# Refined attention: where two batches of exponentials stand on ScalarE, and when the next tile's scores may begin

## The chip, the cores and the metric

One core of a Trainium2 chip runs the whole program in one launch. The metric is the device time of that core in microseconds (us), as the median of several executions. The kernel before the change was timed three times.

## What is computed

The program is two transformer-like layers on two batches of 1024 tokens of 128 features, all float32: modulation, attention, mixture of experts, and the same again. The change lies in the attention of the second layer, 16 heads of 64 features. For every pair of a query and a key it refines the scores of all heads by a small network over the heads:

```python
scores = jnp.einsum('bhid,bhjd->bhij', q, k) * scale
...
kerple = -p * jnp.log1p(a * dist[None])
...
hdn = jax.nn.gelu(jnp.dot(combined, w1) + b1, approximate=False)
refined = jnp.dot(hdn, w2) + b2
...
scores = scores + kerple[None] + refined
scores = jnp.where(causal[None, None], scores, -jnp.inf)
weights = jax.nn.softmax(scores, axis=-1)
out = jnp.einsum('bhij,bhjd->bhid', weights, v)
return jnp.dot(out, w_o)
```

`combined` is the 16 scores and the 16 kerple biases of one pair; w1 is 32x32 and w2 32x16.

## The kernel before

The stage is `refined_attention` (L1310), called once per batch from L1858. A batch has 8 tiles of 128 queries. Tile k of the plan is the query tile `TILES[k]`; by the causal mask it has 4, 5, 3, 6, 2, 7, 1 and 8 blocks of 128 keys for k = 0 to 7. Its scores lie in one SBUF buffer, `arena` (`rows` in the code), as 16 groups (g) of 8 queries by 16 heads on the partitions and the keys along the row. Even tiles lie at the left end of the row and odd tiles at the right end, so that two neighbours are there at once, and tile k must be done before tile k+2 takes its place (tile 7's first block of keys lies left of what tile 5 used).

All engines walk one list of steps, which a planner in plain Python makes (`steps`, `ends`, `turns`, `value_blocks`, `o_at`, `y_at`, L1354 to L1397). Each engine has its own program, in which the work of step m stands before that of step m+1, and semaphores join them. A tile passes through these kinds of work:

- S, scores (PE L1458): one entry of scores, two matmuls of up to 512 keys. VectorE scales them out of PSUM (L1606, into `stage` or, every other time, `xT`), and SyncE's queue spreads them by DMA into `arena` (L1446).
- H, hidden (PE L1472): the first product of the small network for a group of queries. VectorE adds a table (L1626), ScalarE takes the Gelu (L1541).
- R, refine (PE L1482): the second product, four steps (`LAG`) later. VectorE adds it to the scores and takes maxima (L1636); GpSimd adds the bias before that (L1586).
- Exponentials (ScalarE L1545), some groups of a tile at once: `ends` maps the step of the last unit of such a batch to (tile, first group, last group). They stand at step `last + LAG + 1`, and where Gelu came before, a table load of ScalarE comes first. VectorE inverts the sums (L1654) and normalizes (L1658), from step `last + behind[k]` on.
- T, a turn (PE L1497): up to four 128x128 transposes of one group into one of three PSUM banks, which ScalarE copies back over `arena` (L1553).
- V, values (PE L1507): per block of 128 keys, 32 matmul instructions in the profile, all at a tile's end, three blocks a step. Then ScalarE (L1560) and VectorE (L1664) copy the result out, PE projects it (Y, L1516), and VectorE adds it to X (L1670, L1673).

In a step PE does H, S, R, V, T, Y in that order; ScalarE does the Gelu, the copies of turns, the exponentials, the heads' copy. The last exponentials of a small tile (tile 4 with 2 blocks, tile 6 with 1) fall among the turns of the older, larger tile (3 and 5).

The entries of tile k+1 may enter the steps as soon as step `o_at[k-1]` has passed, which is the step of the last value block of tile k-1 (`open_entries`, L1364). SyncE waits in the same way for all of that tile's values before the first entry's DMA:

```python
if j == entry0[k] and k >= 2:
    sp.wait_ge(pv_made, k - 1)
```

The "opening" of a tile is, in what follows, the stretch from the last turns of the tile two before it to its first H. H of a tile waits for four entries to land.

## Time and profile before

| what | us |
|---|---|
| runs shown: median of 3 (lowest to highest) | 2711.45 (2704.52 to 2715.64) |
| the profiled execution, own time | 2715.14 |
| its span, from first to last instruction | 2713.2 |
| refined attention, batch 0: first S to last Y | 996.9 to 1695.0 |
| refined attention, batch 1 | 1774.9 to 2471.6 |
| PE busy in the span | 2339.5 |
| ScalarE busy in the span | 1293.5 |

`[4.02 <-ACT arena L1553]` behind a row says that the engine was idle for 4.02 us just before it, and that the instructions of ScalarE's line 1553 ended that.

### The profile page before, as it was taken

To read this page: it belongs to the slowest core of one execution; us is meant where nothing else is said; L and a number is where in the kernel's file an instruction comes from. 1 tells how busy PE (TensorE), PEld (TensorE's weight loads), DVE (VectorE), ACT (ScalarE), POOL (GpSimd) and SP (SyncE) were. 2 spreads that over 40 slices of the span, in tenths; PEclk is the share of its full clock that TensorE was granted. 3 is DMA by queue.
4 is the path that set the end of the run, shared out by engine and by line. 5 is a ranking of instruction groups with operands and counts; after the bars stand their busy time and mean duration, and the time that the engine had idled before them with its cause. 6 is when DMAs were issued, how large, how long until landed. Compare 5 with 4: busy or idle time off the path is not lost. (4 is left out here: it accounts for less than half of the span.)

```text
span 2713.2 us, 33889 instructions
## 1 busy us (share of the span) xinstructions
PE 2339.5 (86%) x11509; PEld 1123.0 (41%) x11509; DVE 1748.1 (64%) x3310; ACT 1293.5 (48%) x2028; POOL 549.8 (20%) x727
## 2 busy tenths in 40 slices
PE   5999989999769379989889798879989788887998
PEld 3433344333358243444443435424444444325433
DVE  5677766776631557756648374567758465574798
ACT  3655546554334136655626445436746456273221
POOL 0000000000042443323214032533314132141000
PEclk9999999999879689999899899989989898997999
DMA  3000000000062223222121120232122120301443
GB/s 100 18 1 1 1 0 0 1 1 1 23 204 70 63 81 87 60 59 66 34 80 53 45 76 1 73 97 67 51 67 67 42 75 18 96 25 61 97 93 78
DMA packets 134956, 144.79 MB, mean 53 GB/s; under 512 B 28625, under 2 KB 106097, under 8 KB 132337
## 3 DMA queue, kind: packets, MB, share of 16 engines
q1 hardware_dynamic: 132752, 138.59, 18.8%
q0 software_dynamic: 2048, 4.20, 0.5%
q8 instruction: 89, 1.46, 0.2%
q14 instruction: 67, 0.54, 0.1%
HBM read 50.85 MB, written 20.59 MB: 26 GB/s over the span
## 5 line engine op out<-in xcount | busy, mean ns | idle before, releaser
L1541 ACT ACTIVATE work<-work 128x1024 f32<-128x1024 f32 (+24 forms) x304 | 281.1, 932 | 458.3 <-DVE work L1626 456.8
L1586 POOL TENSOR_TENSOR arena<-arena,score_tab 128x512 f32<-128x512 f32 (+27 forms) x384 | 363.1, 948 | 583.5 <-PE ps L1472 583.4
L1626 DVE TENSOR_TENSOR work<-ps,hid_tab 128x512 f32<-128x512 f32 (+30 forms) x768 | 352.8, 510 | 190.0 <-PE ps L1472 187.3
L569 ACT ACTIVATE ca_p<-ca_s,exp_shift 128x1024 f32<-128x1024 f32 x256 | 271.7, 1111 | 250.9 <-PE ca_s L512 250.8
L1472 PE MATMUL ps<-arena,kron 64*128 64x512 f32 (+24 forms) x1216 | 320.5, 607 | 76.8 <-DMA arena<-xT 70.7
L1482 PE MATMUL ps<-work,kron 128*64 128x512 f32 (+24 forms) x1216 | 306.9, 583 | 50.1 <-DVE mx L1636 41.5
L1458 PE MATMUL ps<-kT,qs 128*128 128x512 f32 (+7 forms) x768 | 293.8, 509 | 12.4 <-DVE qs L1615 5.3
L581 DVE TENSOR_TENSOR ca_acc<-ca_acc,ca_p 128x1024 f32<-128x1024 f32 x192 | 233.1, 1214 | 72.1 <-ACT ca_p L569 65.1
L512 PE MATMUL ca_s<-qT,kT 64*128 64x512 f32 x1024 | 258.7, 624 | 4.0 <-PEq L66 3.6
L523 PE MATMUL ca_o<-ca_p,V 128*64 128x512 f32 x1024 | 247.5, 605 | 0.0
L1497 PE MATMUL ps<-ident,arena 128*128 128x128 f32 x1152 | 206.7, 306 | 37.5 <-ACT arena L1553 23.6
L1497 PEld LDWEIGHTS ps<-ident,arena 128*128 128x128 f32 x1152 | 144.4, 154 | 218.2 <-issue 169.0
L1636 DVE CUSTOM_DVE_ANT_0 arena<-ps,arena 128x512 f32<-128x512 f32 (+27 forms) x384 | 190.3, 511 | 41.8 <-PE ps L1482 40.7
L1553 ACT ACTIVATE arena<-ps 128x512 f32<-128x512 f32 (+3 forms) x384 | 172.8, 483 | 92.4 <-PE ps L1497 91.5
L1458 PEld LDWEIGHTS ps<-kT,qs 128*128 128x128 f32 x768 | 134.2, 203 | 124.8 <-issue 76.2
L1545 ACT ACTIVATE arena<-arena,nmax 128x576 f32<-128x576 f32 (+47 forms) x256 | 183.0, 717 | 0.5
L1472 PEld LDWEIGHTS ps<-arena,kron 64*128 64x128 f32 x1216 | 97.0, 194 | 186.0 <-issue 131.6
L230 POOL TENSOR_TENSOR ln_v<-ln_v,expo 128x8 f32<-128x8 f32 x8 | 13.0, 1642 | 792.5 <-DVE ln_v L214 792.5
L1482 PEld LDWEIGHTS ps<-work,kron 128*64 128x64 f32 x1216 | 64.0, 139 | 244.3 <-issue 155.8
L512 PEld LDWEIGHTS ca_s<-qT,kT 64*128 64x128 f32 x1024 | 89.8, 189 | 168.2 <-issue 88.9
L1606 DVE TENSOR_SCALAR stage<-ps 128x1024 f32<-128x1024 f32 (+7 forms) x96 | 87.5, 912 | 92.6 <-issue 59.1
L1507 PE MATMUL ps<-arena,V 128*64 128x128 f32 x2304 | 135.1, 280 | 10.9 <-ACT arena L1553 10.9
(257 smaller groups left out, 2997.0 us busy)
## 6 DMA issues: line engine op xcount, KB each, us to landing
arena<-stage SPq DMA_DIRECT2D x80, 256.0 KB, 3.5
arena<-xT SPq DMA_DIRECT2D x80, 256.0 KB, 3.5
wb<-expert_weights SPq DMA_DIRECT2D x32, 512.0 KB, 6.4
queries<-arena SPq DMA_DIRECT2D x16, 512.0 KB, 3.5
stage<-queries SPq DMA_DIRECT2D x14, 512.0 KB, 4.5
arena<-stage SPq DMA_DIRECT2D x16, 224.0 KB, 3.1
arena<-xT SPq DMA_DIRECT2D x16, 224.0 KB, 3.1
second_weights<-second SPq DMA_DIRECT2D x1, 3472.0 KB, 15.0
```

The lines of the kernel that those rows point to most:

```text
L512: last = nc.tensor.matmul(S[n % 2][:, s * BANK:(s + 1) * BANK], kT[r, a, kb * P:(kb + 1) * P], qT[r, a, half * BANK:(half + 1) * BANK], st ...
L523: last = nc.tensor.matmul(O[g % 2][DH * s:DH * s + DH, :], V[:, kb, 2 * a + s, :], probs[n % RING][:, s * BANK:(s + 1) * BANK], start=(kb ...
L569: nc.scalar.activation(probs[n % RING][:, :], S[n % 2][:, :], ACT.Exp, bias=room[:, a:a + 1]).then_inc(exp_made, 1)
L581: nc.vector.tensor_tensor(acc[g % 2][:, :], before[:, :], probs[n % RING][:, :], op=ALU.add).then_inc(acc_step, 1)
L1458: last = nc.tensor.matmul(hp(m, x)[:, 0:w], qs[:, a, f, :], kT[:, a, at:at + w], start=True, stop=True)
L1472: last = nc.tensor.matmul(hp(m, a)[:, 0:groups * w].rearrange("p (g w) -> p g w", g=groups), kron1[half, :], F(n)[half, :, :], start=True, ...
L1482: last = nc.tensor.matmul(rp[64 * a:64 * a + 64, 0:w], kron2[:, 0:64], hs(n)[:, a * BANK:a * BANK + w], start=True, stop=True)
L1497: last = nc.tensor.transpose(z(t)[:, (c - c0) * P:(c - c0 + 1) * P], rows[:, g, at:at + P], ident[:, :])
L1541: nc.scalar.activation(h2, h2, ACT.Gelu).then_inc(gelu_made, 1)
L1586: last = nc.gpsimd.tensor_tensor(f, f, score_tab[:, start:start + w], op=ALU.add)
L1626: last = nc.vector.tensor_tensor(hs(n)[:, a * BANK + i * w:a * BANK + i * w + w], hp(m, a)[:, i * w:i * w + w], hid_tab[:, start:start + w ...
L1636: last = nc.vector.tensor_tensor_reduce(out=f, in0=rp[:, i * w:i * w + w], in1=f, scale=1.0, scalar=2 * NEG, op0=ALU.add, op1=ALU.max, acc ...
```

## The change

Two things change, in the planner and in the waits that go with it.

A batch of exponentials whose step would come before the older tile's last turn is held back (`held`) to that turn's step; within a step ScalarE's copies of turns stand ahead of exponentials. VectorE's inversion and normalization of that batch move by as many steps. In the plan this falls on two batches of each `refined_attention`: the first of tile 4 (from step 141 to step 143, next to the second at 144) and the only one of tile 6 (from step 211 to step 221).

Entries of a new tile may enter as soon as the value blocks of the tile two before that lie under *their* keys are done (`freed_by`, `may_add`), in place of all its blocks; those of the second half of the heads (f = 1) come after the projection. The values now add 1 to `pv_made` for each block, and all waits on it count blocks.

The steps from tile 5's opening on come 1 step earlier, and from tile 7's opening on 3 steps earlier, since steps with neither S nor H fall out; those hold no work of their own.

```diff
--- before.py
+++ after.py
@@ -1351,7 +1351,7 @@
     behind = [LAG + (4 if length[k] > BANK else 5 if length[k] > P else 6) for k in range(NT)]
 
 
-    steps, unit_step, ends, turns, value_blocks, o_at, y_at = [], [], {}, [], [], [], []
+    steps, unit_step, ends, held, turns, value_blocks, o_at, y_at = [], [], {}, {}, [], [], [], []
     entry = 0
     entry_step = []
 
@@ -1361,31 +1361,49 @@
         entry_step.append(len(steps) - 1)
         entry += 1
 
-    def open_entries(k):
-
-        if entry and entry == entry0[k + 1] and entry < J and len(steps) < entry_step[-1] + 7:
-            return entry
-        return entry0[min(k + 2, NT)] if k < 1 or len(steps) > o_at[k - 1] else entry0[k + 1]
+    def blocks_to(k):
+        return sum(i + 1 for i in TILES[:k])
+
+    def freed_by(j):
+
+        K, f, at, w, pair = entries[j]
+        lo, hi = base[K] + at, base[K] + at + w
+        return max([jb for jb in range(TILES[K - 2] + 1) if base[K - 2] + jb * P < hi and base[K - 2] + (jb + 1) * P > lo], default=-1)
+
+    def may_add(k):
+
+        if entry == J or entries[entry][0] > k + 1:
+            return False
+        K, f = entries[entry][0:2]
+        if entry and entry == entry0[K] and len(steps) < entry_step[-1] + 7:
+            return False
+        if K < 2:
+            return True
+        if f:
+            return len(steps) > y_at[K - 2]
+        return len(steps) > max([step for step, kk, jb in value_blocks if kk == K - 2 and jb <= freed_by(entry)], default=-1)
 
     for k in range(NT):
         for n in of_tile[k]:
             while entry <= needs[n]:
-                if entry < open_entries(k - 1 if entries[entry][0] == k else k):
+                if may_add(k):
                     add_entry()
                 else:
                     steps.append(None)
             steps.append(("H", n))
             unit_step.append(len(steps) - 1)
-            if entry < open_entries(k):
+            if may_add(k):
                 add_entry()
         begin = y_at[-1] + 1 if k else 0
+        turned = turns[-1][0] if k else -1
         lo = 0
         for size in sizes[k]:
             hi = lo + size
             last = unit_step[max(n for n in of_tile[k] if units[n][1] < hi)]
             ends[last] = (k, lo, hi)
             rate = 2 if hi == NG else 1
-            begin = max(begin, last + behind[k] + 2)
+            held[last] = max(0, turned - last - LAG)
+            begin = max(begin, last + held[last] + behind[k] + 2)
             pieces = [(k, g, c) for g in range(lo, hi) for c in range(0, length[k] // P, 4)]
             turns += [(begin + i // rate, *x) for i, x in enumerate(pieces)]
             begin = turns[-1][0] + 1
@@ -1437,8 +1455,8 @@
                     sp.wait_ge(f_in[0], 32 * (j // 2))
                     sp.dma_start(stage[0][:, :].rearrange("p (a q) -> p a q", q=P),
                                  q_dram[:, :, TILES[k] * P:(TILES[k] + 1) * P]).then_inc(q_in, 16)
-                if j == entry0[k] and k >= 2:
-                    sp.wait_ge(pv_made, k - 1)
+                if k >= 2 and (j == entry0[k] or freed_by(j) > freed_by(j - 1)):
+                    sp.wait_ge(pv_made, blocks_to(k - 2) + freed_by(j) + 1)
                 if f and k >= 2 and entries[j - 1][1] == 0:
                     sp.wait_ge(y_made, k - 1)
                 sp.wait_ge(hp_read, 2 * (place[entry_step[j]] + 1))
@@ -1507,8 +1525,7 @@
                     last = nc.tensor.matmul(O(j // 4)[DH * (h % 2):DH * (h % 2) + DH, (j % 4) * P:(j % 4 + 1) * P],
                                             V[:, jb, h, :], rows[:, :, at + QR * h:at + QR * (h + 1)],
                                             start=(jb == 0 and j % 4 == 0), stop=(jb == blocks - 1), skip_group_check=True)
-                if jb == blocks - 1:
-                    last.then_inc(pv_made, 1)
+                last.then_inc(pv_made, 1)
 
             def project(k):
                 pe.wait_ge(oT_out, 2 * k + 2)
@@ -1554,7 +1571,7 @@
                                      z(t)[:, 0:blocks * P].rearrange("p (c r h) -> p c h r", h=H, r=QR), ACT.Copy).then_inc(z_out, 1)
 
             def heads_out(k):
-                act.wait_ge(pv_made, k + 1)
+                act.wait_ge(pv_made, blocks_to(k + 1))
                 if k:
                     act.wait_ge(y_made, k)
                 nc.scalar.activation(oT(k)[:, 0:4, :], O(0).rearrange("p (j q) -> p j q", q=P), ACT.Copy).then_inc(oT_out, 1)
@@ -1565,10 +1582,10 @@
                 for t in range(len(turns)):
                     if turns[t][0] == m:
                         transposed_out(t)
-                if m - LAG - 1 in ends:
-                    k, lo, hi = ends[m - LAG - 1]
-                    for g in range(lo, hi):
-                        exponential(k, g)
+                for last, (k, lo, hi) in ends.items():
+                    if last + LAG + 1 + held[last] == m:
+                        for g in range(lo, hi):
+                            exponential(k, g)
                 if m in o_at:
                     heads_out(o_at.index(m))
 
@@ -1658,7 +1675,7 @@
                 nc.vector.tensor_scalar(row(k, g), row(k, g), esum[:, k % 2, g:g + 1], None, op0=ALU.mult).then_inc(p_normed, 1)
 
             def heads_out(k):
-                dve.wait_ge(pv_made, k + 1)
+                dve.wait_ge(pv_made, blocks_to(k + 1))
                 if k:
                     dve.wait_ge(y_made, k)
                 nc.vector.tensor_copy(oT(k)[:, 4:8, :], O(1).rearrange("p (j q) -> p j q", q=P)).then_inc(oT_out, 1)
@@ -1685,7 +1702,7 @@
                         maxima(m - LAG)
                 for part in range(2):
                     for last, (k, lo, hi) in ends.items():
-                        if last + behind[k] + part == m:
+                        if last + held[last] + behind[k] + part == m:
                             middle = (lo + hi + 1) // 2
                             if part == 0:
                                 invert(k, lo, hi)
```

Three places show what moves. The names are those of the buffers: `arena` the scores, `esum` their sums, `nmax` the negative maxima, `ps` PSUM, `qs` and `kT` queries and keys, `work` the hidden layer, `stage` and `xT` the scaled scores on their way out.

First ScalarE at tile 5's opening. Rows `arena<-ps` are copies of tile 3's turns, rows `arena,esum<-arena,nmax` the exponentials of tile 4. Before:

```order
L1553 ACTIVATE arena<-ps 128x512
L1553 ACTIVATE arena<-ps 128x256
L1545 ACT_TABLE_LOAD
L1545 ACTIVATE arena,esum<-arena,nmax 128x144 x2
L1545 ACTIVATE arena,esum<-arena,nmax 128x160 x2
L1545 ACTIVATE arena,esum<-arena,nmax 128x176 x2
L1545 ACTIVATE arena,esum<-arena,nmax 128x192 x2
L1545 ACTIVATE arena,esum<-arena,nmax 128x208 x2
L1553 ACTIVATE arena<-ps 128x512
L1553 ACTIVATE arena<-ps 128x256
L1545 ACTIVATE arena,esum<-arena,nmax 128x224 x2
```

With the change:

```order
L1570 ACTIVATE arena<-ps 128x512
L1570 ACTIVATE arena<-ps 128x256
L1570 ACTIVATE arena<-ps 128x512
L1570 ACTIVATE arena<-ps 128x256
L1562 ACT_TABLE_LOAD
L1562 ACTIVATE arena,esum<-arena,nmax 128x144 x2
L1562 ACTIVATE arena,esum<-arena,nmax 128x160 x2
L1562 ACTIVATE arena,esum<-arena,nmax 128x176 x2
L1562 ACTIVATE arena,esum<-arena,nmax 128x192 x2
L1562 ACTIVATE arena,esum<-arena,nmax 128x208 x2
L1562 ACTIVATE arena,esum<-arena,nmax 128x224 x2
L1562 ACTIVATE arena,esum<-arena,nmax 128x240 x2
```

The table load and ten exponentials stood ahead of the copies of tile 3's last two turns; now all sixteen stand behind them. At tile 7's opening the sixteen exponentials of tile 6 stood in the same way ahead of the copies of tile 5's last thirteen turns, and now stand behind them.

Second PE at tile 7's opening: `ident` rows are turns, `V` rows values of tile 5, `kT,qs` scores of tile 7, `w_out` the projection of tile 5, the `kron_10` row the first H of tile 7. Before:

```order
L1497 MATMUL ps<-ident,arena 128x128 x52
L1507 MATMUL ps<-arena,V 64x128 x112
L1458 MATMUL ps<-kT,qs 128x512 x2
L1516 MATMUL ps<-w_out,arena 128x128 x8
L1458 MATMUL ps<-kT,qs 128x512 x2
L1497 MATMUL ps<-ident,arena 128x128 x2
L1458 MATMUL ps<-kT,qs 128x512 x2
L1497 MATMUL ps<-ident,arena 128x128 x2
L1458 MATMUL ps<-kT,qs 128x512 x2
L1497 MATMUL ps<-ident,arena 128x128 x2
L1472 MATMUL ps<-arena,kron_10 128x512 x2
```

With the change:

```order
L1515 MATMUL ps<-ident,arena 128x128 x52
L1525 MATMUL ps<-arena,V 64x128 x48
L1476 MATMUL ps<-kT,qs 128x512 x2
L1525 MATMUL ps<-arena,V 64x128 x48
L1476 MATMUL ps<-kT,qs 128x512 x2
L1525 MATMUL ps<-arena,V 64x128 x16
L1476 MATMUL ps<-kT,qs 128x512 x2
L1533 MATMUL ps<-w_out,arena 128x128 x8
L1476 MATMUL ps<-kT,qs 128x512 x2
L1490 MATMUL ps<-arena,kron_10 128x512 x2
L1515 MATMUL ps<-ident,arena 128x128 x2
L1476 MATMUL ps<-kT,qs 128x448 x2
```

Two of the four entries of scores now stand between value blocks, the third behind the last block and the fourth behind the projection. The three pairs of tile 6's turns that stood among the scores stand behind the first H. At tile 5's opening the first entry now stands in the middle of tile 3's value blocks, the second ahead of the projection, and two stay behind it.

Third VectorE at tile 5's opening, from the second entry's scaling on: `stage<-ps` and `xT<-ps` scale scores out, `arena<-arena,esum` normalizes tile 4, `yg` and `X` add tile 3's result. Before:

```order
L1606 TENSOR_SCALAR xT<-ps 128x1024
L1670 TENSOR_TENSOR yg<-ps,gate 128x128
L1673 TENSOR_TENSOR X<-X,yg 128x128
L1654 RECIPROCAL esum<-esum 128x6
L1658 TENSOR_SCALAR arena<-arena,esum 128x224 x2
L1658 TENSOR_SCALAR arena<-arena,esum 128x240
L1606 TENSOR_SCALAR stage<-ps 128x1024
L1658 TENSOR_SCALAR arena<-arena,esum 128x240
L1658 TENSOR_SCALAR arena<-arena,esum 128x256 x2
L1606 TENSOR_SCALAR xT<-ps 128x1024
```

With the change:

```order
L1623 TENSOR_SCALAR stage<-ps 128x1024
L1687 TENSOR_TENSOR yg<-ps,gate 128x128
L1690 TENSOR_TENSOR X<-X,yg 128x128
L1671 RECIPROCAL esum<-esum 128x6
L1675 TENSOR_SCALAR arena<-arena,esum 128x224 x2
L1675 TENSOR_SCALAR arena<-arena,esum 128x240
L1675 TENSOR_SCALAR arena<-arena,esum 128x176
L1675 TENSOR_SCALAR arena<-arena,esum 128x192 x2
L1675 TENSOR_SCALAR arena<-arena,esum 128x208 x2
L1623 TENSOR_SCALAR xT<-ps 128x1024
```

Between the scaling of the third entry and that of the fourth there were three normalizations; now there are eight, the reciprocal and the addition of tile 3's result. Of the ten normalizations of tile 4 that before came during tile 3's values, five stand here and five between the scaling of the second entry and that of the third.

## Rows read from the trace of the kernel before

**Rows 1.** The page, busy time of each engine (share of the span) and instructions.
```profile
PE 2339.5 (86%) x11509; PEld 1123.0 (41%) x11509; DVE 1748.1 (64%) x3310; ACT 1293.5 (48%) x2028; POOL 549.8 (20%) x727
```

**Rows 2.** Waits of PE, batch 0: waiter, releaser, us in total, times, longest.
```profile
PE ps L1497 <- ACT arena L1553: 11.0, 5, 5.4
PE ps L1507 <- ACT arena L1553: 5.5, 3, 4.0
```

**Rows 3.** Timeline, PE, batch 0, 1343 to 1395 us: start, length, operation, [idle before].
```profile
1343.80 1.08 PE L1482 MATMUL ps<-work,kron 128*64 128x512 f32 x4
1348.90 13.36 PE L1507 MATMUL ps<-arena,V 128*64 128x128 f32 x192 [4.02 <-ACT arena L1553]
...
1364.01 1.95 PE L1516 MATMUL ps<-w_out,arena 128*128 128x128 f32 x16
...
1371.52 1.88 PE L1458 MATMUL ps<-kT,qs 128*128 128x512 f32 x4
...
1379.34 2.08 PE L1472 MATMUL ps<-arena,kron 64*128 64x512 f32 x4 [5.72 <-DMA arena<-xT]
...
1393.32 0.44 PE L1497 MATMUL ps<-ident,arena 128*128 128x128 f32 x2
```

**Rows 4.** Timeline, ACT, batch 0, 1342 to 1349 us.
```profile
1342.45 1.28 ACT L1545 ACT_TABLE_LOAD   x1
1343.75 0.41 ACT L1545 ACTIVATE arena<-arena,nmax 128x144 f32<-128x144 f32 x1
...
1348.01 0.84 ACT L1553 ACTIVATE arena<-ps 128x512 f32<-128x512 f32 x2
```

**Rows 5.** Timeline, PE, batch 0, 1511 to 1577 us.
```profile
1511.02 6.16 PE L1497 MATMUL ps<-ident,arena 128*128 128x128 f32 x35 [5.36 <-ACT arena L1553]
1517.87 12.45 PE L1507 MATMUL ps<-arena,V 128*64 128x128 f32 x224 [0.69 <-ACT arena L1553]
...
1547.61 2.08 PE L1472 MATMUL ps<-arena,kron 64*128 64x512 f32 x4 [5.68 <-DMA arena<-xT]
...
1564.85 1.97 PE L1507 MATMUL ps<-arena,V 128*64 128x128 f32 x32
1570.08 1.68 PE L1472 MATMUL ps<-arena,kron 64*128 64x392 f32 x4 [3.27 <-DMA arena<-xT]
...
1573.59 3.31 PE L1516 MATMUL ps<-w_out,arena 128*128 128x128 f32 x16
```

**Rows 6.** Timeline, ACT, batch 0, from 1504 us: the first exponential of tile 6.
```profile
1504.89 0.31 ACT L1545 ACTIVATE arena<-arena,nmax 128x32 f32<-128x32 f32 x1
```

**Rows 7.** Timeline, PE, batch 1, the same two places.
```profile
2126.92 13.46 PE L1507 MATMUL ps<-arena,V 128*64 128x128 f32 x192 [4.07 <-ACT arena L1553]
...
2288.29 6.54 PE L1497 MATMUL ps<-ident,arena 128*128 128x128 f32 x35 [5.37 <-ACT arena L1553]
```

**Rows 8.** Timeline, DVE, batch 0, 1350 to 1375 us.
```profile
1350.95 1.25 DVE L1658 TENSOR_SCALAR arena<-arena,esum 128x176 f32<-128x176 f32 x5
...
1369.66 0.84 DVE L1658 TENSOR_SCALAR arena<-arena,esum 128x224 f32<-128x224 f32 x3
...
1373.50 1.23 DVE L1606 TENSOR_SCALAR xT<-ps 128x1024 f32<-128x1024 f32 x1
```

**Rows 9.** Windows: stretch, length, PE, PEld, DVE, ACT, POOL busy (x), PEclk, DMA, GB/s.
```profile
1348.90:1354.40 5.50, 5.50 (x52) 5.50 (x54) 3.23 (x11) 2.82 (x12) 0.00 (x0) 0.50 0.02 4
...
1511.00:1514.80 3.80, 3.78 (x18) 3.80 (x19) 3.77 (x18) 2.91 (x6) 0.00 (x0) 0.50 0.02 4
1514.80:1517.20 2.40, 2.37 (x19) 1.78 (x17) 0.23 (x1) 2.15 (x5) 0.00 (x0) 1.00 0.00 0
1517.90:1530.20 12.30, 12.30 (x224) 12.18 (x224) 0.00 (x0) 0.00 (x0) 0.00 (x0) 1.00 0.01 3
```

**Rows 10.** Timeline, PE, batch 0, 1204 to 1215 us: the opening of tile 3.
```profile
1204.08 0.85 PE L1482 MATMUL ps<-work,kron 128*64 128x376 f32 x4
...
1212.74 2.08 PE L1472 MATMUL ps<-arena,kron 64*128 64x512 f32 x4 [5.28 <-DMA arena<-xT]
```

## The prediction

> **What bounds the kernel now.** I first read the busy time of each engine: PE is the busiest, at 86% of the span, and ScalarE has half of that [rows 1]. So an exponential on ScalarE costs time only where PE waits for ScalarE. The waits of PE in one batch show two such places: turns wait 11.0 us in all for ScalarE's copies of earlier turns, values 5.5 us, and nearly half of the first and most of the second is one single wait each (5.4 and 4.0 us) [rows 2]. PE's timeline then shows where. At tile 5's opening PE has finished R at 1344.88 and stands still for 4.02 us until the values of tile 3 start at 1348.90 [rows 3]. ScalarE's timeline says why: in that gap it loads a table and does ten exponentials of tile 4, and the last two copies of tile 3 come only at 1348.01 [rows 4]. At tile 7's opening the same happens among the turns: PE waits 5.36 us [rows 5] while the sixteen exponentials of tile 6 run, the first at 1504.89 [rows 6]. Batch 1 repeats both, with 4.07 and 5.37 us [rows 7].
>
> The other large waits of an opening are not ScalarE's. The first H waits 5.72 us (tile 5) or 5.68 us (tile 7) for the DMA of the fourth entry of scores [rows 3, 5]. From the end of that entry's matmuls, 1371.52 + 1.88 = 1373.40, to H at 1379.34 are 5.9 us: VectorE's scaling, 1.23 us [rows 8], and 4.6 us of transfer. I call this the tail; it stays.
>
> **Tile 5's opening.** The copies now go ahead of the table load, so the values start when R ends: 4.02 us off. The values then also run faster. After the wait the granted clock was 0.50, and 52 matmuls took 5.50 us, 0.106 us each; at 1.00, 224 took 12.30 us, 0.055 each [rows 9]. Before the wait PE had been working, so I expect the clock to stay up. The 192 matmuls took 13.36 us [rows 3] and would take 192 x 0.0556 = 10.67: 2.7 us off. (The 0.0556 is 12.45 us over 224 [rows 5].) The bound below is that they start slowly anyhow: 0.
>
> The exponentials are not free of followers. They now end about 1344.2 + 1.28 + 4.26 (the ten, 1343.75 to 1348.01 [rows 4]) + six at 0.5 = 1353; VectorE's normalizations wait for them, but stand behind the second entry's scaling, at about 1359. That cover of 6 us is enough.
>
> The scores: before, from the start of the values to H were 1379.34 - 1348.90 = 30.44 us, 27.75 without the slow clock. With the change PE's row is values, four scores and the projection, without the wait for tile 3's addition among them: 10.67 + 4 x 1.88 + 1.95 = 20.1 [rows 3], then the tail of 5.9. But eight normalizations now stand between the scaling of the third entry and of the fourth, 0.84 + 1.25 us [rows 8], and with the scaling itself (1.23) that is 3.3 us against the 1.88 that PE gives between the two ends. With the reciprocal and tile 3's addition I take 2.0 us of delay; the bounds are 1.4 and 2.4. That makes 20.1 + 5.9 + 2.0 = 28.0, and the opening by key blocks loses 0.3 us here: two entries come earlier, the fourth does not, and it is the fourth that H waits for.
>
> Behind that, tile 4's turns come one or two steps later relative to tile 5. Three of them that filled waits now stand where PE has no gap: 3 x 0.44 = 1.3 us [rows 3]. Sum for batch 0: 4.0 + 2.7 - 0.3 - 1.3 = 5.1 us off. In batch 1 the wait is 4.07 and the values 13.46 us [rows 7]: 5.2 us.
>
> **Tile 7's opening.** The wait of 5.36 us goes [rows 5]. The 35 transposes behind it took 6.16 us because the clock had fallen: 18 in 3.80 us at 0.50, 19 in 2.40 us at 1.00 [rows 9]. All at the faster rate are 35 x 0.126 = 4.4: 1.7 us off (bound below: 0). From the start of the values to H: before 29.74 us; now 12.45 + 4 x 1.88 + 1.95 + 5.9 = 27.8, since no wait for the addition of tile 5's result is left among the scores and VectorE's eight normalizations fit beside the projection. That is 1.9 us off. Back on the path come two pairs of tile 6's turns, 0.9 us, and tile 6's values: before, these 32 matmuls, 1.97 us, ran while PE waited for the entry that H needs at 1570.08 [rows 5]; now they stand behind that H. So that wait grows from 3.27 to about 5 us, and 2.0 us are lost. Sum for batch 0: 5.4 + 1.7 + 1.9 - 0.9 - 2.0 = 6.1 us; in batch 1, with 5.37 us and 6.54 us [rows 7], 6.5.
>
> The longer wait can also leave the clock down for longer. The projection behind it took 3.31 us at the low clock [rows 5], 1.95 at the high one [rows 3]: I take 1.3 us once, and bound it by 0 and four times that.
>
> **Tile 3's opening.** Two of its four entries enter earlier, but the row ahead of the fourth holds the same work less one R of 0.85 us [rows 10], and VectorE's scaling of the second entry now holds up an R for about as long. I take 0, within 1 us either way a batch. The added semaphore steps of the values, the extra waits of SyncE's queue (each long satisfied when its entry is scaled) and the three empty steps I cost at nothing: no engine works in them.
>
> **The sum:** 5.1 + 5.2 + 6.1 + 6.5 - 1.3 = 21.6, say 22 us. The profiled execution took 2715.1 us, so 2693; it lies 3.7 us above the median of the runs shown, so the forecast against that median is 2711.5 - 22 = 2689.5, which I give as 2690. Every engine runs a fixed program, so nothing later absorbs the gain. About 0.5%, 13.6 us, is what a measurement of this kernel can tell from no change. Taking the slow starts of the values and turns as not cured in half of the places gives 18, the tile 3 bounds add 2 either way, so the forecast's own range is 2685 to 2697.
>
> **Rivals.** One is that what comes back on the path costs more: at both openings turns, values and normalizations now share the row with H and R, and each gap that they make costs. If every one of these returns is double (0.3 + 1.3 in tile 5, 0.9 + 2.0 in tile 7, 4.5 us a batch) and the clock takes its 1.3 us in all four openings, 22 - 9 - 3.9 = 9 us remain: 2702. For it: PE's row there is dense, and turns there do wait for copies behind a Gelu. Against it: the counts are exact. Chance 0.17.
>
> The second is about the clock of the turns. Rows first: between 1511.02 and 1517.18 PE did transposes alone, and the granted clock went from 0.50 to 1.00 at 1514.8, in the midst of them [rows 5, 9]. The Trainium skill, "TensorE: Matmul & The Clock Gate", Part 4 on transposes, says that transposes do not count as work to the clock, so that the full clock does not engage for them; by that rule the clock would fall in the 4.4 us of turns that now follow without a break. The trace disagrees with it here. If transposes alone did lose the clock, the 35 would take 35 x 0.211 = 7.4 us in place of 4.4, and the values behind them would lose 2.7 us: 5.7 a batch, 11 in all, and 11 of the 22 us remain: 2701. Chance 0.06.
>
> The third is the clock of the values, and ends on the other side. Scores now stand between value blocks, and the values no longer follow a steady stretch. If the values of tiles 3 and 5 all ran at the low clock, 416 matmuls a batch x (0.106 - 0.055) = 21 us, 42 in both: 20 us slower, 2732. It ends slower than before from half of the 832 matmuls on. For it: the values of tile 3 do start at 0.50. Against it: that start follows a wait of 4 us, and both runs of values reach 1.00 and stay there [rows 9]. Chance 0.04.
>
> That the change does not do what it says has a part in the sum already: the fourth entry gains nothing from opening by key blocks.
>
> **How the numbers follow.** Forecast 0.73, the others 0.17, 0.06 and 0.04. The bound of faster by over 0.5% is 2698: nearly all of the forecast and a little of the first two rivals lie below, 0.75. The rest of them is within 0.5%: 0.21. Slower is the third: 0.04. The range holds the forecast's own, both rivals at 2701 and 2702 in part, and 5 us at the lower end for a clock that falls less often elsewhere too: 2680 to 2703.
>
> **What would show it.** Right: no wait of 4 us before tile 3's values and no wait of 5 us among tile 5's turns; those values in 10.7 us with PEclk at 1.00; from the values' start to H 28 us at both; the wait at tile 7's fifth entry of scores grown to 5 us; normalizations ahead of the fourth scaling at tile 5, and its H still waiting 5 us or more. Wrong: new waits of PE for turns' copies behind H, a PEclk of 0.50 over the values, or a gain that differs between the batches by more than 3 us.

## The result, and the profile after

The changed kernel takes **2685.60 us** (median of 4 runs, 2682.57 to 2686.59), the kernel before in the same series 2713.11 us (4 runs, 2704.52 to 2715.64): 27.5 us less by the medians. The ratio, 0.9905 with a 95% interval of 0.9883 to 0.9927, makes it 26 us, as does the 2711.45 us that the forecast started from. The forecast was 22 us less, 2690 us, with a range of 2680 to 2703. The profiled execution took 2685.06 us, with a span of 2683.2 against 2713.2 us before.

The page of the changed kernel, busy times:

```profile
PE 2328.0 (87%) x11509; PEld 1109.1 (41%) x11509; DVE 1749.7 (65%) x3310; ACT 1292.0 (48%) x2028; POOL 549.3 (20%) x727
```

The instructions are as many as before [rows 1]. Only PE's busy time moves, by 11.5 us: the same matmuls, more of them at the full clock. The rest of the 30 us is waiting that has gone. PE's waits in batch 0 (waiter, releaser: us in total, times, longest):

```profile
PE ps L1490 <- DMA arena<-xT: 37.9, 8, 7.3
...
PE ps L1515 <- ACT arena L1570: 6.0, 4, 2.5
```

Turns (L1515) now wait 6.0 us for ScalarE's copies, where it was 11.0 with one wait of 5.4 [rows 2], and the values' wait of 4.0 us is gone. Apart from the one long wait the turns' waits are about as before: 5.6 us in four then, 6.0 us in four now. The H's (L1490) wait for their scores, and that is the largest wait of the stage, as it was before (35.9 us in eight).

ScalarE at tile 5's opening (start, length, operation):

```profile
1343.76 0.87 ACT L1570 ACTIVATE arena<-ps 128x512 f32<-128x512 f32 x2 [0.98 <-PE ps L1515]
1344.65 1.28 ACT L1562 ACT_TABLE_LOAD   x1
...
1352.60 0.49 ACT L1562 ACTIVATE arena<-arena,nmax 128x256 f32<-128x256 f32 x1
```

The copies come first, the table load and all sixteen exponentials behind them, to 1353. PE at the same place:

```profile
1344.07 1.08 PE L1500 MATMUL ps<-work,kron 128*64 128x512 f32 x4
1344.95 5.44 PE L1525 MATMUL ps<-arena,V 128*64 128x128 f32 x96
1350.32 1.98 PE L1476 MATMUL ps<-kT,qs 128*128 128x512 f32 x4
1352.23 5.46 PE L1525 MATMUL ps<-arena,V 128*64 128x128 f32 x96
1357.62 1.98 PE L1476 MATMUL ps<-kT,qs 128*128 128x512 f32 x4
...
1361.23 3.60 PE L1476 MATMUL ps<-kT,qs 128*128 128x512 f32 x8
...
1372.49 2.08 PE L1490 MATMUL ps<-arena,kron 64*128 64x512 f32 x4 [7.31 <-DMA arena<-xT]
...
1392.77 1.25 PE L1490 MATMUL ps<-arena,kron 64*128 64x264 f32 x4 [4.25 <-DMA arena<-xT]
```

The values start as R ends, without the wait of 4.02 us, and two times 96 take 10.9 us in place of 13.36 [rows 3]. From R to the tile's first H there is no gap but one, and that one has grown: 7.31 us for the fourth entry's transfer, 5.72 before.

PE at tile 7's opening:

```profile
1496.71 7.50 PE L1515 MATMUL ps<-ident,arena 128*128 128x128 f32 x52
1504.90 5.46 PE L1525 MATMUL ps<-arena,V 128*64 128x128 f32 x96 [0.69 <-ACT arena L1570]
...
1532.50 2.08 PE L1490 MATMUL ps<-arena,kron 64*128 64x512 f32 x4 [5.60 <-DMA arena<-xT]
...
1534.99 2.12 PE L1476 MATMUL ps<-kT,qs 128*128 128x448 f32 x4
...
1554.96 1.68 PE L1490 MATMUL ps<-arena,kron 64*128 64x392 f32 x4 [4.95 <-DMA arena<-xT]
...
1562.81 1.92 PE L1525 MATMUL ps<-arena,V 128*64 128x128 f32 x32
```

All 52 transposes run in one piece, where a wait of 5.36 us cut them and the 35 behind it took 6.16 us [rows 5]. Tile 6's values (1562.81) now stand behind the fifth H, whose wait has grown from 3.27 to 4.95 us.

Windows over these places (stretch, length, PE busy, PEclk, DMA share, GB/s):

```profile
1344.95:1350.30 5.35, 5.35 (x98) 1.00 0.02 3
1497.40:1500.80 3.40, 3.39 (x26) 0.86 0.00 0
1500.80:1504.20 3.40, 3.40 (x28) 1.00 0.01 2
...
1555.00:1562.00 7.00, 7.00 (x18) 0.66 0.01 2
```

Tile 3's values run at 1.00 from their first matmul, where they started at 0.50 [rows 9], and the transposes end at 1.00. Behind each remaining stall the clock is still down (0.66 after the one of 4.95 us).

Where the time went, from the starts of PE's instructions in both traces (batch 0 / batch 1, us; batch 1 in the same way as batch 0). The stage is refined attention, first S to last Y:

| from … to … | before | after | change | forecast |
|---|---|---|---|---|
| tile 4's last H … tile 3's first value | 19.92 / 20.04 | 15.77 / 15.72 | -4.2 / -4.3 | -4.0 / -4.1 |
| … tile 5's first H | 30.44 / 30.48 | 27.54 / 27.79 | -2.9 / -2.7 | -2.4 |
| … its ninth H | 40.87 / 40.97 | 42.00 / 41.55 | +1.1 / +0.6 | +1.3 |
| tile 6's last H … tile 5's first value | 28.22 / 27.79 | 21.13 / 21.11 | -7.1 / -6.7 | -7.1 / -7.5 |
| … tile 7's first H | 29.74 / 29.75 | 27.60 / 27.60 | -2.1 / -2.2 | -1.9 |
| … its fifth H | 22.47 / 22.81 | 22.46 / 22.49 | 0 / -0.3 | +0.9 |
| … its ninth H | 19.51 / 18.05 | 20.64 / 20.60 | +1.1 / +2.6 | +2.0 |
| rest of the stage | | | -0.4 / -1.5 | 0 |
| stage | 698.0 / 696.7 | 683.6 / 682.2 | -14.4 / -14.5 | -11.2 / -11.7 |

The two stages give 28.9 of the 30.0 us; 1.1 lie outside them, where nothing was changed.

### The profile page after: what moved, and what is told of

Same layout as the page of the kernel before. It is cut to its first block and busy times, and to the rows that moved or that the text cites. A ratio compares the mean times of both kernels' runs of the same rounds, so it can differ in the third digit from the quotient of the medians.

```text
span 2683.2 us, 33901 instructions
## 1 busy us (share of the span) xinstructions
PE 2328.0 (87%) x11509; PEld 1109.1 (41%) x11509; DVE 1749.7 (65%) x3310; ACT 1292.0 (48%) x2028; POOL 549.3 (20%) x727
## 5 line engine op out<-in xcount | busy, mean ns | idle before, releaser
L1490 PE MATMUL ps<-arena,kron 64*128 64x512 f32 (+24 forms) x1216 | 320.5, 607 | 84.3 <-DMA arena<-xT 75.6
L1515 PEld LDWEIGHTS ps<-ident,arena 128*128 128x128 f32 x1152 | 138.9, 151 | 202.6 <-issue 150.8
L1515 PE MATMUL ps<-ident,arena 128*128 128x128 f32 x1152 | 202.8, 301 | 19.3 <-ACT arena L1570 12.1
L1653 DVE CUSTOM_DVE_ANT_0 arena<-ps,arena 128x512 f32<-128x512 f32 (+27 forms) x384 | 189.9, 510 | 42.3 <-PE ps L1500 40.9
L1490 PEld LDWEIGHTS ps<-arena,kron 64*128 64x128 f32 x1216 | 96.8, 193 | 192.4 <-issue 138.4
```

What stands on the lines that cost most here:

```text
L1490: last = nc.tensor.matmul(hp(m, a)[:, 0:groups * w].rearrange("p (g w) -> p g w", g=groups), kron1[half, :], F(n)[half, :, :], start=True, ...
L1515: last = nc.tensor.transpose(z(t)[:, (c - c0) * P:(c - c0 + 1) * P], rows[:, g, at:at + P], ident[:, :])
L1653: last = nc.vector.tensor_tensor_reduce(out=f, in0=rp[:, i * w:i * w + w], in1=f, scale=1.0, scalar=2 * NEG, op0=ALU.add, op1=ALU.max, acc ...
```

## Experiments

All eight compute the whole stage. The first four ran on one chip (before: 2711.74 us, median of 17 runs), the other four on another (before: 2707.51 us, 8 runs); each ratio is against the kernel before on its own chip.

| kernel | median us (runs) | ratio, 95% interval |
|---|---|---|
| only the exponentials held | 2685.78 (6) | 0.9904, 0.9884 to 0.9925 |
| only the opening by key blocks | 2713.58 (12) | 1.001, 1.000 to 1.002 |
| change, tile 4's normalizations earlier | 2682.38 (4) | 0.9897, 0.9878 to 0.9916 |
| that, scores between the values | 2657.45 (5) | 0.9798, 0.9780 to 0.9815 |
| only tile 4's exponentials held | 2695.21 (5) | 0.9951, 0.9935 to 0.9967 |
| change, tile 4's exponentials later still | 2684.04 (4) | 0.9925, 0.9900 to 0.9950 |
| scores between, tile 3's entries in pairs | 2632.59 (4) | 0.9735, 0.9710 to 0.9761 |
| scores between, tile 6's turns three a step | 2654.18 (4) | 0.9806, 0.9789 to 0.9823 |

**Which half does it.** My theory was that the held exponentials bring everything and that the opening by key blocks brings nothing, since the first H waits for the fourth entry, which it does not move. The rival was that both are needed: the held batch empties a place that the early scores then fill.

The hold alone keeps `held` and puts back the former rule for entries, with its wait:

```diff
-                if may_add(k):
+                if entry < open_entries(k - 1 if entries[entry][0] == k else k):
...
-                if k >= 2 and (j == entry0[k] or freed_by(j) > freed_by(j - 1)):
-                    sp.wait_ge(pv_made, blocks_to(k - 2) + freed_by(j) + 1)
+                if j == entry0[k] and k >= 2:
+                    sp.wait_ge(pv_made, blocks_to(k - 1))
```

> The exponentials are held as in the change, but the next tile's scores open only after all values, by the old rule. Theory A (the gain is ScalarE's order and the TensorE clock that it keeps up; opening by key blocks adds about nothing): no wait of PE before tile 3's values or among tile 5's turns, the values of tile 3 in 10.7 us, from the values' start to H about 26.5 us at tile 5 and 27.5 us at tile 7 (the scores no longer wait for the addition of the older tile's result), tile 6's values behind the H that they covered. About 13 to 14 us off a batch, 26 to 28 in all: 2685 to 2688 where before is 2713, within 4 us of the change. Theory B (opening by key blocks carries a real part of the 28): 14 to 20 us off, 2693 to 2699.

Measured: 0.9904, the change's own gain, and 683.6 and 685.6 us for the two stages. Its PE timeline at tile 5's opening:

```profile
1347.19 10.68 PE L1512 MATMUL ps<-arena,V 128*64 128x128 f32 x192
...
1365.20 1.88 PE L1463 MATMUL ps<-kT,qs 128*128 128x512 f32 x4
...
1374.97 2.08 PE L1477 MATMUL ps<-arena,kron 64*128 64x512 f32 x4 [7.67 <-DMA arena<-xT]
```

No wait before the values, and 27.78 us from them to H. I had expected 26.5: all four scores behind the values should leave VectorE time for the normalizations. They stand ahead of the third and fourth scaling here too, and the H is no earlier than in the change (27.54). At tile 7 I had expected 27.5, and it was 29.04 and 29.38, where the change has 27.60. VectorE's timeline shows why: eight normalizations of tile 6 stand ahead of the third scaling, and the fourth waits 1.17 us more for the transfer that still reads its buffer.

```profile
1525.10 1.59 DVE L1662 TENSOR_SCALAR arena<-arena,esum 128x96 f32<-128x96 f32 x8
1526.60 1.22 DVE L1610 TENSOR_SCALAR stage<-ps 128x1024 f32<-128x1024 f32 x1
1528.99 1.23 DVE L1610 TENSOR_SCALAR xT<-ps 128x1024 f32<-128x1024 f32 x1 [1.17 <-DMA arena<-xT]
```

So on top of the hold the early scores do save some 1.5 us a batch there, which is too little for the two ratios to show.

The opening alone takes the hold out:

```diff
-            held[last] = max(0, turned - last - LAG)
+            held[last] = 0
```

> The scores open by key blocks as in the change, but no batch of exponentials is held. Theory A: the waits of 4 and 5.4 us stay, tile 3's values start at the low clock and take about 13.4 us, from the values' start to H 29.6 us at tile 5 (before 30.4) and 27.7 us at tile 7 (before 29.7), and the turns and values that come back on the path take that again: within 4 us of the kernel before, either way. Theory B: 8 to 14 us off, 2699 to 2705.

Measured: 1.001. Both waits stay, as its PE timeline shows:

```profile
1348.85 8.23 PE L1525 MATMUL ps<-arena,V 128*64 128x128 f32 x96 [4.08 <-ACT arena L1570]
...
1379.20 2.08 PE L1490 MATMUL ps<-arena,kron 64*128 64x512 f32 x4 [5.39 <-DMA arena<-xT]
```

From the values to H it takes 30.35 us, as before the change (30.44), though two entries now stand among and right behind the values. At tile 7 the opening does bring H forward by 2.1 us (27.63 in place of 29.74), and by the ninth H that is given back: 22.56 + 21.10 us against 22.47 + 19.51 in batch 0, 43.7 against 40.9 in batch 1. The rival falls: the halves don't need each other, and one of them does all that the times can show.

**Half a hold.** On the kernel with the hold alone, only tile 4's batch is held:

```diff
-            held[last] = max(0, turned - last - LAG)
+            held[last] = max(0, turned - last - LAG) if k == 4 else 0
```

> Only the first batch of tile 4's exponentials is held; tile 6's stay where they were, and the scores open by the old rule. Theory A (each hold frees its own place, independently): the wait of 4 us before tile 3's values is gone and their slow start with it, about 6 us a batch in tile 5's opening; the wait of 5.4 us among tile 5's turns stays as it was. 12 us off before's 2712: 2700. Rival (the holds add up only together, or the clock at tile 5 is lost again): 2706 or more.

Measured: 0.9951, 12.3 us less, as expected. Tile 7's wait is back in the trace, the clock behind it too (timeline, then a window over the first half of the same transposes with all engines' busy times ahead of PEclk):

```profile
1503.36 6.62 PE L1502 MATMUL ps<-ident,arena 128*128 128x128 f32 x35 [5.37 <-ACT arena L1557]
```
```profile
1503.36:1506.80 3.44, 3.44 (x17) 3.44 (x17) 3.41 (x18) 2.58 (x6) 0.00 (x0) 0.50 0.00 0
```

Each opening goes by its own batch. From tile 4's last H to tile 3's first value are 15.8 us, as with the hold alone (15.7); from tile 6's last H to tile 5's first value are 27.9 us, as before (28.2 and 27.8; 20.4 with the hold alone). So tile 4's batch brings about half of the gain. The other half falls to tile 6's batch by difference; it was not held alone, so that the shares add up is not shown by the times.

**The normalizations ahead of the fourth scaling.** The forecast took 2.0 us for them. In VectorE's timeline of the changed kernel they are plain:

```profile
1363.21 1.23 DVE L1623 TENSOR_SCALAR stage<-ps 128x1024 f32<-128x1024 f32 x1 [0.85 <-issue]
1364.35 0.28 DVE L1687 TENSOR_TENSOR yg<-ps,gate 128x128 f32<-128x128 f32 x1
...
1365.09 1.99 DVE L1675 TENSOR_SCALAR arena<-arena,esum 128x224 f32<-128x224 f32 x8
1366.99 1.22 DVE L1623 TENSOR_SCALAR xT<-ps 128x1024 f32<-128x1024 f32 x1
```

PE's matmuls of the third and fourth entry end at 1361.23 + 3.60 = 1364.83; the scaling of the fourth starts at 1366.99. To test that this delay is on the path, the normalizations of tiles with two blocks come two steps earlier:

```diff
-                        if last + held[last] + behind[k] + part == m:
+                        if last + held[last] + behind[k] + part - (2 if length[k] == 2 * P else 0) == m:
```

> The change, but VectorE normalizes the two-block tile 4 two steps earlier, while the values of tile 3 run, so that nothing but the addition of tile 3's result stands ahead of the fourth entry's scaling. Theory A (the fourth entry sets the first H, and the eight normalizations delay it): its scaling starts under 0.3 us after its matmuls end instead of 2.2 us, tile 5's first H comes 2 us earlier in each batch, 4 us in all: about 2681 where the change is at 2685. Rival (the transfer of the third entry or its queue sets H): H does not move, 2685.

Measured: 0.9897, by the ratios 2 us below the change, and the two intervals overlap by most of their width. The trace is sharper. VectorE:

```profile
1362.40 0.29 DVE L1690 TENSOR_TENSOR X<-X,yg 128x128 f32<-128x128 f32 x1
1362.97 1.22 DVE L1623 TENSOR_SCALAR xT<-ps 128x1024 f32<-128x1024 f32 x1 [0.27 <-DMA arena<-xT]
```

The fourth scaling follows the addition at once, and from the values to H it is 26.0 us in both batches, 1.5 and 1.8 us less than in the change. So the delay in VectorE's row was on the path, for the most part; the rest of the 2 us went into a slower last transfer (4.5 us from the end of the fourth scaling to H, 4.3 in the change).

The opposite edit moves tile 4's exponentials four steps further back, so that VectorE must wait for them:

```diff
-                    if last + LAG + 1 + held[last] == m:
+                    if last + LAG + 1 + held[last] + (4 if length[k] == 2 * P else 0) == m:
```

> The change, but the sixteen exponentials of tile 4 stand four steps later still, behind the heads' copy, so that the cover of some 6 us between their end and VectorE's first normalization is gone. Theory A (VectorE waits in order, and the scaling of scores stands behind that wait): the reciprocal waits about 3 us for the tenth exponential, the third and fourth scalings of scores come late, and tile 5's first H is about 2.3 us later than in the change in each batch: 2690 where the change is 2685.6. Rival (VectorE has room to spare there): 2686.

The wait came where it was expected, in VectorE's timeline:

```profile
1363.96 0.22 DVE L1671 RECIPROCAL esum<-esum 128x10 f32<-128x10 f32 x1 [3.18 <-ACT arena L1562]
...
1369.07 1.22 DVE L1623 TENSOR_SCALAR xT<-ps 128x1024 f32<-128x1024 f32 x1
```

H came 29.76 and 30.02 us behind the values, 2.2 us later than in the change. The total can't confirm it: 0.9925 against 0.9905 is some 5 us, but the intervals overlap, and the two stages took 683.1 and 681.4 us, no more than the change's. What hid the loss in this execution can be shown in part. From tile 5's ninth H to tile 6's last H the program is the same in all kernels here but the three with the scores between the values. Here are its windows in the two batches of the kernel with the early normalizations (PE alone):

```profile
1410.39:1478.12 67.73, 63.16 (x314) 1.00 0.22 59
2167.61:2236.89 69.28, 64.72 (x313) 0.98 0.21 58
```

The same instructions took 1.55 us more in batch 1, all of it PE's own time at a clock that fell for a while. In the change both batches had the longer time (69.28 and 69.23), with the late exponentials both the shorter (67.72); over all kernels with that program it was 67.7 to 70.0. An edit of 2 us can be lost in that, so the place itself was the reading to go by.

**Scores between the values.** What is left at both openings is the wait of 7.3 and 5.6 us for the fourth entry. Theory: it is there because two of the four entries' matmuls and all of the last tail come behind the last value, and it goes when the entries stand among the values from the start. Rival: VectorE's scaling and SyncE's queue are the limit, and the wait only moves. On the kernel with the early normalizations, for tiles 3 and 5:

```diff
-        blocks = [(begin + 2 + jb // 3, k, jb) for jb in range(length[k] // P)]
+        joint = k in (3, 5)
+        blocks = [(begin + 2 + (jb // 3 if not joint else 0 if jb < 3 else min(jb - 1, 4)), k, jb) for jb in range(length[k] // P)]
...
-        y_at.append(o_at[-1] + 1)
+        y_at.append(o_at[-1] + (0 if joint else 1))
```

VectorE adds the result of such a tile in the same step, behind its copy of the heads.

> As e3, and the last three value blocks of tile 3 and the last four of tile 5 stand between and behind the second to the fourth entry of scores, one a step, with the projection and the addition of the result in the step of the last block. All four entries need only the first three blocks of keys. Theory A: the fourth entry's transfer of 4.6 us now runs beside value blocks and the projection, so the wait before the first H falls from 7.3 us (tile 5) and 5.6 us (tile 7) to 1 to 2 us, and from the values' start to H are 22 to 23 us in place of 27.6: 9 to 11 us off a batch against the change, about 2665. Rival (the transfers slow down when all four come close together, or VectorE falls behind): a wait of 3 us or more stays, 2675 to 2680.

Measured: 0.9798, 28 us below the change, where I had expected 20, and 25 us below the kernel that it is built on. Its PE timeline:

```profile
1342.01 5.44 PE L1526 MATMUL ps<-arena,V 128*64 128x128 f32 x96
1347.37 3.70 PE L1477 MATMUL ps<-kT,qs 128*128 128x512 f32 x8
...
1361.55 2.05 PE L1534 MATMUL ps<-w_out,arena 128*128 128x128 f32 x16 [0.95 <-DVE arena L1682]
1365.17 1.13 PE L1491 MATMUL ps<-arena,kron 64*128 64x512 f32 x4 [1.57 <-DMA arena<-xT]
...
1382.47 1.25 PE L1491 MATMUL ps<-arena,kron 64*128 64x264 f32 x4 [4.31 <-DMA arena<-xT]
```

H's wait is 1.57 us and the values reach H in 23.16 us (22.28 in batch 1); at tile 7 no wait is left, 23.14 us. The part I had not priced is behind H: its four matmuls took 1.13 us, not 2.08, and tile 5's first to fifth H 17.30 us, not 20.28. The windows over these two stretches, of the change and then of this kernel (all engines' busy times ahead of PEclk):

```profile
1372.49:1392.77 20.28, 16.04 (x56) 7.40 (x57) 9.67 (x16) 6.75 (x12) 5.10 (x4) 0.84 0.23 65
```
```profile
1365.17:1382.47 17.30, 12.99 (x56) 6.17 (x57) 9.66 (x16) 6.63 (x12) 5.09 (x4) 0.94 0.27 76
```

The same 56 matmuls take 3.05 us less, by the clock alone. In the kernel that this one is built on they took 19.02 and 19.75 us, here 17.30 and 17.08. So the stall cost its own length and some 2 to 3 us more behind it.

**The next two stalls**, both on top of that kernel. Tile 3's opening has the same shape: an H that waits 4.55 us for its fourth entry. One more entry is let in behind an H there, so that tile 3's first entries enter two at a time:

```diff
             if may_add(k):
                 add_entry()
+            if entry < J and entries[entry][0:3] == (3, 0, 0) and k == 2 and may_add(k):
+                add_entry()
```

> As e4_scores_between (2657.5), and at tile 3's opening the first four entries of scores enter two at a time, so that the fourth stands one H earlier. Theory A (the fourth entry sets the first H there too): from the end of the fourth entry to H stay 5.6 to 6 us, but tile 3's first H comes about 2 us earlier in each batch: 2653 or 2654. Rival (VectorE, which also serves tile 2's last units there, becomes the bound): no change, 2657.

Measured: 0.9735, the fastest kernel. By the ratios that is 17 us below the one that it is built on, by the spans of the two profiled executions 24 us, where I had expected some 4. The PE timeline of tile 3's first and fifth H, of the kernel with the scores between and then of this one:

```profile
1212.23 2.08 PE L1491 MATMUL ps<-arena,kron 64*128 64x512 f32 x4 [4.55 <-DMA arena<-xT]
...
1232.50 0.76 PE L1491 MATMUL ps<-arena,kron 64*128 64x288 f32 x4 [2.48 <-DMA arena<-xT]
```
```profile
1209.28 2.08 PE L1493 MATMUL ps<-arena,kron 64*128 64x512 f32 x4 [2.10 <-DMA arena<-stage]
...
1225.82 0.76 PE L1493 MATMUL ps<-arena,kron 64*128 64x288 f32 x4
```

The first wait fell by 2.45 us, near what was expected. The second, 2.48 us at the fifth H, which I had not priced, went as well, since the later entries also stand one H earlier: the eighth, which the fifth H waits for, is in PE's row behind the third H and no longer behind the fourth. First to fifth H took 16.5 and 15.4 us in place of 20.3 and 19.9. Another 2 to 5 us came off up to tile 4's last H (90.1 and 91.5 us in place of 95.4 and 93.7). The causes of that part were not taken apart, and part of it can be chance: with one and the same program that stretch took 92.1 to 96.6 us in the other changed kernels.

The other lets tile 6's turns go three a step and its values one step earlier, to bring them back ahead of the fifth H:

```diff
-            rate = 2 if hi == NG else 1
+            rate = 3 if length[k] == P else 2 if hi == NG else 1
...
-        blocks = [(begin + 2 + (jb // 3 ...
+        blocks = [(begin + (1 if length[k] == P else 2) + (jb // 3 ...
```

> As e4_scores_between, with tile 6's turns three a step, so that its values stand ahead of the H that waits for tile 7's eighth entry, as they did before the change. Theory A (these values lost their cover, 1.9 us a batch): the wait at that H falls from 4.9 to about 3 us and up to 2 us a batch come back, less what the denser turns wait for ScalarE's copies: 2654 to 2657. Rival (the copies behind the Gelu stop PE at every third turn): 2658 or more.

Measured: 0.9806 against 0.9798, nothing that the intervals can tell. The trace shows the term: the values stand ahead of the fifth H again, whose wait is 3.28 us, and fifth to ninth H take 18.2 us in place of 20.6; first to fifth took 0.5 us more, the turns' price. So the loss of about 2 us a batch that the forecast put on these values is real, and in the trace it can be had back; the time does not show it.

## Why the prediction was right, and where its sizes were off

**The two waits** went as forecast: table load and exponentials stood ahead of copies that PE needed. By the experiments the hold is the cause: alone it brings the whole gain, and tile 4's batch brings its half without tile 6's.

**The clock behind them** came back in full, as forecast: tile 3's values at 1.00, and tile 5's last turns with nothing of the 0.50 that followed the wait. This settles both rivals on the clock. The values did not lose it to the scores between them. As to the turns, PE did nothing but transposes from 1497.40 to 1504.20, and the granted clock was 0.86 in the first half and 1.00 in the second. The Trainium skill, "TensorE: Matmul & The Clock Gate", Part 4 on transposes, says that the full clock does not engage for them; these rows show otherwise, and the measurement decides.

**From the values to H** the forecast had 28.0 and 27.8 us, and 27.54 / 27.79 and 27.60 were measured. The delay of 2.0 us by the normalizations was 1364.83 to 1366.99, 2.16 us. H came slightly earlier all the same, since the last transfer was shorter: from the end of the fourth scaling, 1366.99 + 1.22, to H are 4.28 us, against 4.6. In the change SyncE issues the third entry 3.8 us ahead of the fourth, and the fourth lands 3.3 us after its issue (median). Before, and with the hold alone, the third was issued 1.9 us ahead, and the fourth took 3.7 us. So I take it that the two transfers hinder each other less.

**What comes back on the path** was the step that was mis-sized. The forecast charged 1.3 us for tile 4's turns, 0.9 for tile 6's, 2.0 for tile 6's values, and 1.3 once for the clock: 9.7 us in both batches. The rows of the table that hold these terms give 1.1 + 0 + 1.1 and 0.6 - 0.3 + 2.6, or 5.1 us. The pairs of tile 6's turns cost nothing, mostly because the entry of scores between them took 2.12 us (1534.99) where it took longer before, with the clock down for longer. PE's timeline of the kernel before:

```profile
1550.10 2.79 PE L1458 MATMUL ps<-kT,qs 128*128 128x448 f32 x4
```

The values' 2.0 us were right on the mean of the batches, and the clock's loss behind the wait at tile 7's fifth H is part of that figure, not a term beside it. The batches differ (1.1 and 2.6) mostly by what the clock cost before the change: the projection behind that wait took 3.31 us in batch 0 [rows 5] and 2.05 in batch 1. The rival with double prices for all of this (2702 us) was therefore on the wrong side.

**Not in the sum** were 1.9 us elsewhere in the two stages and 1.1 us outside. None of the three parts (0.4, 1.5 and 1.1) is more than the 1.55 us by which one unchanged stretch differed above, by the clock; I give them no other cause. With 0.8 us more from the gains, 4.6 less from the returns, and these 3.0, the 21.6 of the sum become the 30.0 of the two traces. The medians show 27.5, so some 2.5 us of it belong to the two executions that were profiled.

**The opening by key blocks** was priced at a loss of 0.3 us at tile 5 and nothing else, and by itself it measured 1.001.

**What I said would show it wrong** did not appear: no PEclk of 0.50 over the values, 14.4 and 14.5 us in the two batches, and no new wait of PE for the turns' copies beside the four that were there before.

## What to carry to other kernels

An engine that is half idle can still hold up the busiest one for the length of a whole batch, when its queue is in order and something short that the other needs stands behind the batch; look at the waiter's releaser, then at what that releaser did just before. Starting some of a tile's transfers sooner brings nothing when the consumer waits for the last of them: move the last one, or put other work between it and its consumer, as the scores among the values did for 25 us. And price a stall of PE with the slower clock behind it, which here added 1.7 to 3 us to stalls of 4 to 7.

## What the runs showed that I had not expected

How much of each gain is the same work run faster. The page's busy times of the scores between, and of those with tile 3's entries in pairs:

```profile
PE 2314.8 (87%) x11509; PEld 1101.7 (42%) x11509; DVE 1749.9 (66%) x3310; ACT 1290.9 (49%) x2028; POOL 548.4 (21%) x727
```
```profile
PE 2299.6 (87%) x11509; PEld 1096.0 (42%) x11509; DVE 1753.0 (67%) x3310; ACT 1289.9 (49%) x2028; POOL 550.4 (21%) x727
```

PE does the same 11509 matmuls in all four kernels, in 2339.5, 2328.0, 2314.8 and 2299.6 us, while the spans are 2713.2, 2683.2, 2653.9 and 2629.5 and the mean granted clock is 0.929, 0.934, 0.943 and 0.951. So 11.5 of the first 30.0 us, 13.2 of the next 29.3 and 15.2 of the last 24.4 were shorter matmuls and not shorter waits: from two fifths to three fifths of each step. These are single executions: with the late exponentials PE was busy for 2317.9 us at a span of 2679.9, 10 us less than in the change at nearly the same time, so that the shares are rough. My expectations priced the waits and, behind the H's, left the clock out. For the scores between the values that is most of what I had missed; for tile 3's pairs it is only a part, beside the wait at the fifth H.
